# Normed columns of the prepared chunks from a transposed input layout, and a reordered prologue

## The diff under test

For the 12 chunks of `prep` tasks, the two transposition steps `turn0` and `turn1` are gone. A second input, `x_columns`, holds `x` with the last two axes exchanged; the host makes it. The chunk's columns are loaded from it, its rows are loaded as before for the statistics alone, and means and inverse deviations are stored to a small tensor in DRAM and loaded back spread over all 128 partitions. VectorE subtracts and multiplies whole columns, straight into `h_t`, from which the projections read. The next prepared chunk begins 8 ticks or more after the end of `value1` of the one before. In the prologue, chunk 1 has its layernorm by itself ahead of chunks 2 and 3, and TensorE makes 22 transpositions of the identity, whose results are not used, ahead of chunk 0. A Newton round of every layernorm has three instructions in place of four.

```diff
-PREP_STEPS = ("turn0", "turn1", "k0", "q0", "value0", "dist_k0", "dist_q0", ...)
+PREP_STEPS = ("k0", "q0", "value0", "dist_k0", "dist_q0", ...)
+NORM_TICKS = 8
+WARM = 22
...
                         ready = tick + 4
+                        if kind == "prep":
+                            ready = max(tick + 1, span[task, "value1"][1] + NORM_TICKS if task[0] == "prep" else 0)
...
-X_AT = beside((max(begin(task, "turn0") - 18, 0), task) for task in NORMED)
-PREP_LN_AT = beside((max(begin(task, "turn0") - (8, 6, 5, 3)[part], 0), (task, part)) for task in NORMED for part in range(4))
+def norm_tick(task):
+    return max(begin(task, "k0") - 5, 1)
...
+STATS_AT = beside((norm_tick(task) - (12, 11, 10)[part], (task, part)) for task in NORMED for part in range(3))
+STATS_OUT_AT = beside((norm_tick(task) - 8, task) for task in NORMED)
+STATS_IN_AT = beside((norm_tick(task) - 5, task) for task in NORMED)
+NORM_AT = beside((norm_tick(task) + half, (task, half)) for task in NORMED for half in range(HALVES))
...
+        x_cols = h_prep[:, :, :].rearrange("p n d -> p (n d)").rearrange("p (a t) -> p a t", a=HALVES)
+        spread_norm = x_prep[:, :, :].rearrange("p n d -> p (n d)").rearrange("p (w t) -> p w t", w=2)
...
+                    sp.dma_start(out=x_cols, in_=x_columns[b, :, at].rearrange("(a p) t -> p a t", p=P)).then_inc(columns_loaded, 16)
...
+                for task in STATS_OUT_AT.get(tick, ()):
+                    sp.wait_ge(prep_ln, ln_before(task) + STAT_STEPS)
+                    sp.dma_start(out=norm_rows.rearrange("w (p n) -> p w n", n=TT), in_=norm[:, :, :]).then_inc(norm_stored, 16)
+                for task in STATS_IN_AT.get(tick, ()):
+                    sp.wait_ge(norm_stored, 16 * NORM_NO[task])
+                    sp.dma_start(out=spread_norm, in_=norm_rows.unsqueeze(0).broadcast_to([P, 2, CHUNK])).then_inc(norm_loaded, 16)
...
+            pe.wait_ge(ident_loaded, 16)
+            for _ in range(WARM):
+                pe.transpose(ps_step[:, 0:P], ident[:, :], ident[:, :])
...
+            def normed_columns(task, half):
+                n = Count(ln_before(task) + STAT_STEPS + 2 * half)
+                if half == 0:
+                    v.wait_ge(columns_loaded, 16 * NORM_NO[task])
+                    v.wait_ge(norm_loaded, 16 * NORM_NO[task])
+
+                    before = (NORMED[NORM_NO[task] - 2], "value1") if NORM_NO[task] > 1 else (PREPS[0], "q1")
+                    v.wait_ge(step_mm, STEP_NO[before] + 1)
+                v.tensor_tensor(x_cols[:, half, :], x_cols[:, half, :], spread_norm[:, 0, :], ALU.subtract).then_inc(prep_ln, n.step())
+                v.wait_ge(prep_ln, n.total())
+                v.tensor_tensor(h_t[:, half, :], x_cols[:, half, :], spread_norm[:, 1, :], ALU.mult).then_inc(prep_ln, n.step())
...
-            first_layernorms()
+            first_layernorms((1,), second_x_loaded, second_ln)
+            first_layernorms((2, 3), first_x_loaded, first_ln)
```

More of the change, by code:

```diff
@@ L31 @@
 NEWTON = 3
-LN_STEPS = 4 + 4 + 3 + 4 * NEWTON + 4
-FIRST_LN_STEPS = 12 + 12 + 3 + 4 * NEWTON + 12
+LN_STEPS = 4 + 4 + 3 + 3 * NEWTON + 4
+STAT_STEPS = 4 + 4 + 3 + 3 * NEWTON + 1
+NORM_STEPS = STAT_STEPS + 4
+FIRST_LN_STEPS = 8 + 8 + 3 + 3 * NEWTON + 8
+SECOND_LN_STEPS = 4 + 4 + 3 + 3 * NEWTON + 4
 TERMS = 3
@@ L39 @@
 ROWS = SHIFT_ROW + 1
-PREP_STEPS = ("turn0", "turn1", "k0", "q0", "value0", "dist_k0", "dist_q0", "k1", "q1", "value1", "dist_k1", "dist_q1")
+PREP_STEPS = ("k0", "q0", "value0", "dist_k0", "dist_q0", "k1", "q1", "value1", "dist_k1", "dist_q1")
 LATE_STEPS = ("k1", "q1", "dist_k1", "dist_q1")
@@ L294, in later, with x_tick @@
     return tick + 1 if tick % KT == KT - 2 else tick
-X_AT = beside((max(begin(task, "turn0") - 18, 0), task) for task in NORMED)
-PREP_LN_AT = beside((max(begin(task, "turn0") - (8, 6, 5, 3)[part], 0), (task, part)) for task in NORMED for part in range(4))
+def norm_tick(task):
+    return max(begin(task, "k0") - 5, 1)
+def x_tick(task):
+    n = NORMED.index(task)
+    return max(begin(task, "k0") - 24, norm_tick(NORMED[n - 1]) + 2 if n else 0)
+X_AT = beside((x_tick(task), task) for task in NORMED)
+STATS_AT = beside((norm_tick(task) - (12, 11, 10)[part], (task, part)) for task in NORMED for part in range(3))
+STATS_OUT_AT = beside((norm_tick(task) - 8, task) for task in NORMED)
+STATS_IN_AT = beside((norm_tick(task) - 5, task) for task in NORMED)
+NORM_AT = beside((norm_tick(task) + half, (task, half)) for task in NORMED for half in range(HALVES))
 WEIGH_AT = beside((weigh_gap(task, half, side), (task, half, side)) for task, half in WEIGHTS for side in range(2))
@@ L341, in total, with preln_block @@
         return self.before + self.steps
-def preln_block(nc, x, qkv_wT, out_wT, r_wT, k_wT, v_wT, cen_hds, del_hds, cen_hsd, del_hsd,
+def preln_block(nc, x, x_columns, qkv_wT, out_wT, r_wT, k_wT, v_wT, cen_hds, del_hds, cen_hsd, del_hsd,
                 log_scales, log_amps, movement, temperature, mu_r, mu_k, ident_in, headmask_in, out):
@@ L392, in preln_block @@
         h_t = sb("h_t", [P, HALVES, CHUNK])
+        norm = sb("norm", [P, 2, TT])
         qk = sb("qk", [P, 2, CHUNK])
@@ L441, in preln_block @@
         attn_kept = nc.dram_tensor("attn_kept", [NB, D, T], F32, kind="Internal").ap()
+        norm_rows = nc.dram_tensor("norm_rows", [2, CHUNK], F32, kind="Internal").ap()
         shift_rows = nc.dram_tensor("shift_rows", [NB, HALVES * P // S, T], F32, kind="Internal").ap()
@@ L454, in preln_block @@
         first_x_loaded = sem("first_x_loaded")
+        second_x_loaded = sem("second_x_loaded")
         first_ln = sem("first_ln")
+        second_ln = sem("second_ln")
         first_mm = sem("first_mm")
@@ L460, in preln_block @@
         x_loaded = sem("x_loaded")
+        columns_loaded = sem("columns_loaded")
+        norm_stored = sem("norm_stored")
+        norm_loaded = sem("norm_loaded")
         prep_ln = sem("prep_ln")
@@ L533, in ln_before @@
         def ln_before(task):
-            return LN_STEPS * NORM_NO[task]
+            return LN_STEPS + NORM_STEPS * (NORM_NO[task] - 1)
         def x_rows_of(what, b, i):
@@ L614, in _ @@
             sp.dma_start(out=wqkv[:, :, :], in_=qkv_wT.rearrange("(a p) n -> p a n", p=P)).then_inc(weights_loaded, 16)
-            for i in range(1, NC):
+            sp.dma_start(out=first_x[1], in_=x_rows_of(x, 0, 1)).then_inc(second_x_loaded, 16)
+            for i in range(2, NC):
                 sp.dma_start(out=first_x[i], in_=x_rows_of(x, 0, i)).then_inc(first_x_loaded, 16)
@@ L667, in _ @@
                     sp.wait_ge(prep_ln, ln_before(task))
-                    sp.dma_start(out=x_prep[:, :, :], in_=x_rows_of(x, *task[1:])).then_inc(x_loaded, 16)
+                    b, i = task[1:]
+                    at = slice(i * CHUNK, (i + 1) * CHUNK)
+                    sp.dma_start(out=x_prep[:, :, :], in_=x[b, at, :].rearrange("(p n) d -> p n d", n=TT)).then_inc(x_loaded, 16)
+                    sp.wait_ge(first_mm, FIRST_NO["turn01"] + 1)
+                    sp.dma_start(out=x_cols, in_=x_columns[b, :, at].rearrange("(a p) t -> p a t", p=P)).then_inc(columns_loaded, 16)
                 for u in LEAVE_AT.get(tick - INVERT_PARTS - 3, ()):
@@ L813, in prep_piece @@
             def prep_piece(task, name, part):
-                bank = ps_step[:, :]
                 kind, _, i = task
@@ L819, in prep_piece @@
                 index = int(name[-1])
[L820 to L824, removed]
+                if kind == "prep" and name == "k0" and part == 0:
+                    pe.wait_ge(prep_ln, ln_before(task) + NORM_STEPS)
+                if name.startswith("value"):
                     mm = rows_in_quarters(src, wqkv, index, part, 2 * D)
@@ L918, in first_turn @@
                     pe.wait_ge(prep_ln, LN_STEPS)
+                elif i == 1:
+                    pe.wait_ge(second_ln, SECOND_LN_STEPS)
                 else:
@@ L1239, in newton @@
                     v.wait_ge(steps_sem, n.total())
-                    v.tensor_tensor(ln_a, ln_y, ln_v, ALU.mult).then_inc(steps_sem, n.step())
+                    v.tensor_tensor(ln_a, ln_y, ln_y, ALU.mult).then_inc(steps_sem, n.step())
                     v.wait_ge(steps_sem, n.total())
-                    v.tensor_tensor(ln_a, ln_a, ln_y, ALU.mult).then_inc(steps_sem, n.step())
+                    v.scalar_tensor_tensor(out=ln_a, in0=ln_a, scalar=-0.5, in1=ln_v, op0=ALU.mult, op1=ALU.mult).then_inc(steps_sem, n.step())
                     v.wait_ge(steps_sem, n.total())
-                    v.tensor_scalar(ln_a, ln_a, -0.5, 1.5, ALU.mult, ALU.add).then_inc(steps_sem, n.step())
-                    v.wait_ge(steps_sem, n.total())
-                    v.tensor_tensor(ln_y, ln_y, ln_a, ALU.mult).then_inc(steps_sem, n.step())
+                    v.scalar_tensor_tensor(out=ln_y, in0=ln_a, scalar=1.5, in1=ln_y, op0=ALU.add, op1=ALU.mult).then_inc(steps_sem, n.step())
             def rsqrt_seed(moments, ln_v, ln_y, ln_a, steps_sem, n):
@@ L1271, in layernorm @@
```

(53 more changed lines are left out.)

## What the kernel has to compute

```python
x = L0_attn_x
x = x + _L0_attn_ref(_layernorm(x), ...)     # 16 heads, 16 splats
x = x + _L0_ffn_ref(_layernorm(x), ...)

def _layernorm(x, axis=-1, eps=1e-05):
    m = jnp.mean(x, axis=axis, keepdims=True)
    v = jnp.var(x, axis=axis, keepdims=True)
    return (x - m) / jnp.sqrt(v + eps)

# attention
qkv = (x @ qkv_w.T).reshape(Bx, Tx, 3, Hx, hd)
q_weights = jnp.exp(q_dists * inv_var)       # k_weights likewise
logits = jnp.einsum('bihs,bjhs,hs->bijh', q_weights, k_weights, amplitudes)
attention = softmax(logits / temp, axis=2)
out = jnp.einsum('bijh,bjhd->bihd', attention, v) @ out_w.T

# feed-forward, on the second layernorm's result
r = sigmoid(xr @ W_r.T); k_act = square(relu(xk @ W_k.T))
out = r * (k_act @ W_v.T)
```

## Where the time went without the edit

| what | value |
|---|---|
| time, median of 3 runs | 2220.7 us (2220.63 to 2221.1) |
| the profiled execution's own time | 2220.4 us |
| its span | 2218.6 us |
| TensorE matmul busy | 2157.1 us (97%), 20414 instructions |
| ScalarE busy | 2005.7 us (90%) |
| VectorE busy | 900.4 us (41%) |
| DMA | 180.37 MB moved, mean 81 GB/s |
| chain that ended last, by engine | PE 74%, ACT 23%, DVE 2% |
| granted TensorE clock | 0.998 of full speed |

### One profiled run, no edit

How to read it: one execution, slowest core, us unless ns; L and a number is a source line. 1 busy time by engine, 2 the same in 40 slices (tenths; PEclk the granted TensorE clock), 3 DMA queues, 4 the chain that set the end, 5 groups by cost and what they waited for, 6 DMA issues and landing times.

```text
span 2218.6 us, 47541 instructions
## 1 busy us (share of the span) xinstructions
PE 2157.1 (97%) x20414; PEld 912.3 (41%) x20414; DVE 900.4 (41%) x1958; ACT 2005.7 (90%) x2194; POOL 387.7 (17%) x490
## 2 busy tenths in 40 slices
PE   6999999999999999999999999999999999999998
PEld 4433433434443444434344343443444344334445
DVE  5234244335345254443534435244343343323336
ACT  3799999999999898999999999999999999999995
POOL 0242422422111221302203022220300000000001
PEclk9999999999999999999999999999999999999999
DMA  5732525225222323321532223421243121311111
GB/s 147 189 101 71 133 71 139 82 70 135 62 84 78 94 84 77 99 59 42 151 91 74 77 68 98 94 78 42 76 114 80 37 68 42 56 32 37 42 40 39
DMA packets 172805, 180.37 MB, mean 81 GB/s; under 512 B 84992, under 2 KB 110976, under 8 KB 172576
## 3 DMA queue, kind: packets, MB, share of 16 engines
q1 hardware_dynamic: 163312, 162.32, 27.0%
q0 software_dynamic: 7168, 14.69, 2.9%
q10 hardware_dynamic: 2096, 0.14, 0.1%
HBM read 86.45 MB, written 75.89 MB: 73 GB/s over the span
## 4 chain that ended last, share of the span: by engine, by line
PE 74%; ACT 23%; DVE 2%; issue 1%; DMA 1%; SPq 0%; DVEq 0%
PE ps_pv L764 33%; ACT probs L1078 22%; PE ps_scores L745 21%; PE ps_step L792 16%; PE ps_step L809 2%; PE ps_scores L777 1%; ACT weight L1142 1%; DMA gate_in<-x 1%; PE ps_scores L782 1%; PE ps_step L771 0%; PE ps_scores L787 0%; PE ps_scores L786 0%; DVE first_stats L1288 0%; DVE den_all L1571 0%; DVE h_ffn L1277 0%
## 5 line engine op out<-in xcount | busy, mean ns | idle before, releaser
L1078 ACT ACTIVATE probs<-ps_scores 128x1024 f32<-128x1024 f32 x2048 | 1931.6, 1042 | 144.1 <-PE ps_scores L745 139.9
L764 PE MATMUL ps_pv<-probs,vals 128*32 128x512 f32 (+1 forms) x8720 | 1067.9, 578 | 3.3 <-DVE o_raw L1420 2.4
L745 PE MATMUL ps_scores<-q_aug,k_aug 49*128 49x512 f32 x4096 | 718.8, 440 | 33.2 <-ACT probs L1078 25.8
L745 PEld LDWEIGHTS ps_scores<-q_aug,k_aug 49*128 49x128 f32 x4096 | 333.9, 184 | 684.0 <-ACT probs L1078 646.2
L764 PEld LDWEIGHTS ps_pv<-probs,vals 128*32 128x32 f32 x8720 | 299.7, 141 | 282.2 <-issue 181.0
L1208 POOL DMA_DIRECT2D packed<-qk x224 | 112.8, 509 | 772.8 <-DVE qk L1353 756.9
L1213 POOL TENSOR_TENSOR packed<-qk 32x512 f32<-32x512 f32 x224 | 234.8, 1048 | 16.9
L1558 DVE RECIPROCAL den_all<-den_all 128x128 f32<-128x128 f32 x252 | 223.1, 922 | 0.6
L1218 POOL TENSOR_TENSOR k_act<-k_act 128x512 f32<-128x512 f32 x28 | 29.8, 1063 | 972.7 <-DVE k_act L1356 972.7
L1420 DVE COPY o_raw<-ps_pv 128x512 f32<-128x512 f32 x64 | 44.2, 691 | 301.0 <-PE ps_pv L764 301.0
L1353 DVE COPY qk<-ps_step 128x512 f32<-128x512 f32 x56 | 38.6, 690 | 210.9 <-PE ps_step L792 210.9
(11 more groups left out here) (208 smaller groups left out, 1052.2 us busy)
## 6 DMA issues: line engine op xcount, KB each, us to landing
k_aug<-k_parts SPq DMA_DIRECT2D x128, 192.0 KB, 4.5
q_aug<-q_parts SPq DMA_DIRECT2D x128, 192.0 KB
k_parts<-parts SPq DMA_DIRECT2D x32, 512.0 KB, 3.0
q_parts<-parts SPq DMA_DIRECT2D x32, 512.0 KB, 3.6
packed<-qk POOLq DMA_DIRECT2D x224, 64.0 KB, 2.2
x_ffn<-x SPq DMA_DIRECT2D x18, 512.0 KB, 4.5
k_parts<-parts SPq DMA_DIRECT2D x32, 256.0 KB, 3.2
q_parts<-parts SPq DMA_DIRECT2D x32, 256.0 KB, 4.1
```

The costliest lines, as they stand in the source:

```text
L745: mm = pe.matmul(ps_scores[:, g % RING, e, :], k_aug[rows, s % 2, pair, kt * P:(kt + 1) * P], q_aug[rows, u % 2, pair, :], start=True, sto ...
L764: mm = pe.matmul(ps_pv[32 * c:32 * c + 32, at], vals[:, s % 2, kt, :, c], probs[:, tick % PROB_SLOTS, c, at], start=(kt == 0), stop=(kt == ...
L1078: act.activation(probs[:, tick % PROB_SLOTS, 2 * pair:2 * pair + 2, :], ps_scores[:, g % RING, :, :], ACT.Exp).then_inc(probs_ready, 1)
```

## Timing with the edit

The edit hardly moved the run time (-0.39%).

The changed kernel takes 2211.87 us (median of 6 runs, 2211.33 to 2213.16) against 2220.82 us before: the ratio is 0.9961 with a 95% interval of 0.9950 to 0.9972, so it is 8.9 us faster. The profiled execution itself took 2213.16 us with a span of 2211.4 us, where the kernel before had 2218.6 us; the two traces thus differ by 7.2 us. The profiled execution of the changed kernel is the slowest of its six.

A forecast was written before the change was run, and what follows sets the result against it. The prediction took TensorE to bound the units where side pieces fill the gaps, and ScalarE in gaps with few or none. From 2220.7 us it took 10 for transpositions and 4.5 for the prologue: about 2206 us, range 2198 to 2215.

The forecast's parts named there:

- Transpositions are 14 to 15 us of TensorE's chain, of which about 10 us are saved: Units: removing 96 transposing matmuls frees 14 to 15 us of chain; a third off for ScalarE's pace, about 10 saved.
- The added transfers stay hidden, and VectorE's change is near nothing: Prepared chunks: about 1 MB more transfers each, issued many ticks ahead, stay hidden; VectorE, 41% busy, changes by near nothing.
- The rival: VectorE's column operations await spread statistics, delaying evictions: 2 us for each of 12 chunks, 2230 us; slower by over 0.2%: 0.05.
- The prologue gives 4.5 us: chunk 1 projected near 22.4 us: Prologue: chunk 1 normed by itself and TensorE busy beforehand start its projection about 4.4 us earlier; counted as 4.5 us.
- Sum 2206 us: Whole kernel: 2220.7 less 10 and 4.5 gives about 2206 us; faster by over 0.2%: 0.87.

## Afterwards

### Why the prediction held in the total and where its steps failed

The main cause of the 8.9 us is that two gains of different kinds met one stall. The prologue starts the units 4.9 us earlier. The units, the 64 stretches of 32 exponentials that make up most of the time, could have gained 10.8 us, because the side work of prepared chunks is laid closer and leaves units 41 to 46 nearly free of it; but one late transfer in unit 30 took back most of that, and in the trace of the changed kernel the units gain 2.3 us. That the stall is the cause was shown by clearing SyncE's line of issues at that place: with one feed-forward task's loads moved ahead of the stores, the statistics' store ahead of the others and one chunk's stores of values behind, and nothing left out, the kernel took 2204.93 us, and that unit 33.9 us in place of 42.1.

- *Transpositions are 14 to 15 us of TensorE's chain, of which about 10 us are saved.* This step failed in its mechanism. With three quarters of the transposing left out and all else in place the kernel took 2220.0 us (ratio 0.9998, 0.9989 to 1.0008). A transposition stood in the chain with 0.59 us, but the value product behind it waits for exponentials of the same gap; less TensorE work there became idle time, 0.60 in place of 0.28 us. What the removal gives is room for other pieces. With it and a shorter pause between prepared chunks, which the forecast did not count, the layout becomes closer and empties units 41 to 46, which fall to ScalarE's pace, 183.4 us in place of 199.9, while the units up to 29 pay 8.1 us for holding more. With the transpositions gone and the old pause kept, the layout leaves 67 of 100 pieces in units 41 to 46, with both changes 17; how the time divides was not measured. The forecast had the room go to other pieces and later gaps become empty, as they did; it priced it by the wrong thing, and the size, 10.8 us with the stall removed, came out near by chance.
- *The added transfers stay hidden, and VectorE's change is near nothing.* Failed, and it is the largest error: busy time is indeed the same (900.4 and 899.6 us), and outside unit 30 the statistics and their transfers cost 0.7 and 0.8 us in two units and nearly nothing in the others. But VectorE and SyncE work through their lists in order. In unit 30 the statistics of a prepared chunk put VectorE 4.1 us behind, the store of attention rows that follows is issued late, and nine more issues, among them the statistics' store, stand ahead of the one load that TensorE needs, the attention columns of a feed-forward task: 9.45 us from the first store to that load. TensorE waits 5.85 us, and comes back at half its clock (granted 0.51) for the next matmuls; the quarter of the unit around the wait is 8.2 us longer. Without the statistics the wait is 2.87 us; with them, and the load moved straight behind its store, it is gone.
- *The rival: VectorE's columns wait in line for the spread statistics (means and deviations loaded back to all partitions), 2 us for each of 12 chunks, 2230 us.* It did not happen: in the changed kernel no wait of VectorE for the spread statistics is seen. The late transfer stood in the same line of issues, but it was another one, and it held TensorE, once. With the feed-forward load alone moved ahead VectorE did wait for the spread statistics, 4.5 us in one chunk, and 1.1 us with the whole line cleared.
- *The prologue gives 4.5 us: chunk 1 projected near 22.4 us.* Held: 21.44 us, and 4.9 us at the first exponential. The extra goes with the shorter Newton rounds ahead of chunk 0, which the forecast left out: its transpositions begin at 10.78 us, and at 11.58 with rounds of four instructions. Both parts of the new prologue are needed: without the transpositions of the identity the first exponential starts 2.2 us later. What they give hangs on TensorE's clock: with the prologue alone put into the kernel before, the clock fell to 0.52 from 12.9 to 16.3 us, the first eight projections took 5.21 us in place of 3.70, and the trace shows a gain of 3.1 us, the medians 2.6.
- *Sum 2206 us, measured 2211.87.* The missing 6 us are the stall; with it removed the kernel takes 2204.93 us. That the time still lies in the range of 2198 to 2215 us is in part luck: the term of 10 us for the units measured 2.3, its mechanism was another, and the range was wide enough to take that up.

The Trainium skill's "DMA: Bandwidth & Descriptors" ("Issuing engines are not separate DMA queues") says that issuing from several engines saves only the sequencer's time for issuing, which it calls usually small beside the transfer. The trace agrees for one transfer: the late load's issue took 0.47 us, and TensorE started on its data 5.45 us after it began. But in one line the issues add up: the 14 from the first store to that load took 9.45 us.

The Trainium skill's "TensorE: Matmul & The Clock Gate" ("What's actually happening") has the array at 1.2 GHz after idling and at 2.4 GHz when busy. The trace agrees: 1.00 up to the wait of 5.85 us, 0.51 behind it, with 8 value products in 1.96 in place of 1.09 us.

### What to carry to other kernels

An instruction that stands in the chain of waits with its full length need not be worth that length: look at what stands behind it on the same engine, and what that needs. Work removed from in front of a wait only lengthens the wait.

When work is laid into gaps by a program, count removed work as room, and look at where the freed units fall; and after each new layout walk the issuing engine's line, since one late load at one place can cost much of what the change brings, here 7 us of some 16.

A transfer's tick says when it may be issued, not when it is: on an engine that issues in order, put the loads that TensorE waits for ahead of stores that nobody is waiting for.

### What was not expected of the hardware

- Some statistics on four columns, usually 0.16 to 0.17 us each on VectorE, took up to 1.00 us (at 1049.10 us) while GpSimd ran its tensor operations (1049.04 to 1053.45 us). That GpSimd is the cause was not tried.
- Transpositions of the identity ahead of the work did not always keep TensorE at its upper clock: behind nearly equal idle times it stayed at 1.00 in one trace and was 0.52 from 12.9 to 16.3 us in another.
- At the very start the profile's clock row cannot be read alone: it says 1.00 for the kernel before where the first eight projections took 6.14 us, which take 3.70 in the changed kernel.
